# New gates for the row gathers, and one table lookup moved ahead of the first products

## What was changed

The gates of the last 21 gathers (numbers 41 to 61) change. The preparation of lookup 11 and the lookup 10 itself move ahead of the first tile's units, so the counts 41 to 44 now come from lookup 10 and 45 to 48 from the first tile's units. With the new gates no gather waits for a count in the middle of the first three tiles' units: the waits are for counts in the lookups and layers, or for the last count of a tile's units (48, 56, 64). ScalarE finishes the one-hot of lookup 10 before it copies the result of lookup 9.

```diff
     PROGRESS_AT = [0, 0, 0, 0, 1, 2, 3, 4, 5, 7, 8, 9, 10, 12, 13, 14, 15, 16, 17, 18, 20,
                    21, 22, 23, 24, 25, 26, 27, 28, 29, 30, 31, 32, 33, 34, 35, 36, 37, 38, 39, 40,
-                   42, 43, 44, 45, 47, 48, 49, 51, 52, 53, 54, 56, 56, 58, 58, 60, 61, 62, 63, 64, 66]
+                   41, 42, 43, 48, 49, 50, 51, 56, 56, 57, 58, 59, 59, 64, 64, 65, 65, 66, 66, 67, 67]
...
-        steps = units(0) + [("write", 0), ("prepare", FP - 1), ("pick", FP - 2)] + quads(9, 10) + [("pick", FP - 1)]
+        steps = [("prepare", FP - 1), ("pick", FP - 2)] + units(0) + [("write", 0)] + quads(9, 10) + [("pick", FP - 1)]
         steps += quads(10, 12) + [("read", 0)] + units(1) + [("write", 1), ("layer1", 0)] + quads(12, 13)
...
                 make_last_hot(x + 1)
-                if x + 1 < FP - LATE:
-                    finish_last_hot(x + 1)
+                finish_last_hot(x + 1)
                 pick_copy(x)
-                if x + 1 == FP - LATE:
-                    finish_last_hot(x + 1)
```

## What the kernel has to compute

```python
e = jnp.stack([tbl_0[ids[:, 0]], ..., tbl_26[ids[:, 26]]], axis=1)
z = jnp.einsum('bnd,bmd->bnm', e, e)[:, i, j]      # i, j = triu_indices(27, k=1)
h = jnp.concatenate([z.reshape(512, -1), dense_ctx], axis=1)
h = jnp.maximum(h @ W_top1 + b_top1, 0.0)
h = jnp.maximum(h @ W_top2 + b_top2, 0.0)
y = h @ W_top3
```

## Where the time went without the edit

| what | value |
|---|---|
| measured time, median (range of 3 runs) | 118.95 us (118.67 to 119.74) |
| profiled execution, its span | 119.14 us, 117.3 us |
| TensorE busy | 101.3 us (86%) |
| VectorE busy | 74.1 us (63%) |
| ScalarE busy | 70.6 us (60%) |
| GpSimd busy | 64.8 us (55%) |
| chain that ended last | PE 62%, DMA 13%, issue 11%, POOL 7%, ACT 5% |

### Profiler output for the unedited kernel

How to read it: one execution, slowest core, us unless ns; L and a number is a source line. 1 busy time by engine, 2 the same in 40 slices (tenths; PEclk the granted TensorE clock), 3 DMA queues, 4 the chain that set the end, 5 groups by cost and what they waited for, 6 DMA issues and landing times.

```text
span 117.3 us, 2384 instructions
## 1 busy us (share of the span) xinstructions
PE 101.3 (86%) x959; PEld 83.6 (71%) x959; DVE 74.1 (63%) x82; ACT 70.6 (60%) x101; POOL 64.8 (55%) x74
## 2 busy tenths in 40 slices
PE   4976999999599996399997898977797799999693
PEld 4935878668486874277885796966785697899590
DVE  3199999999999954999890595023232342752330
ACT  5199978999999934999969449223320353052021
POOL 2277756777367755676586567473665363007100
PEclk9999999999999999855999999999999999999999
DMA  2999897678885569328436115671165125325300
GB/s 43 285 367 244 234 313 252 254 194 272 272 201 226 216 215 257 117 60 220 172 96 263 49 49 196 114 219 28 51 200 102 27 89 167 47 81 109 28 1 0
DMA packets 14424, 18.57 MB, mean 158 GB/s; under 512 B 8720, under 2 KB 9812, under 8 KB 14414
## 3 DMA queue, kind: packets, MB, share of 16 engines
q1 hardware_dynamic: 10276, 13.03, 36.2%
q0 software_dynamic: 2112, 4.13, 13.4%
q10 hardware_dynamic: 2026, 1.27, 4.0%
HBM read 16.65 MB, written 1.77 MB: 157 GB/s over the span
## 4 chain that ended last, share of the span: by engine, by line
PE 62%; DMA 13%; issue 11%; POOL 7%; ACT 5%; SPq 0%; DVE 0%; ACTq 0%
PE psG L399 32%; PE psG L420 13%; POOL rows L359 7%; DMA rows<-in_tbl,ids_sb 5%; PE psG L453 5%; PE psT L376 4%; DMA pick_ids<-in_picked_ids 4%; PE psH L399 3%; PE psH L470 2%; DMA last_pair_grams<-gram 2%; DMA zT<-last_pair_grams 2%; ACT hot L649 2%; PE psH L482 2%; ACT hot L656 1%; ACT parts L641 0%
## 5 line engine op out<-in xcount | busy, mean ns | idle before, releaser
L359 POOL DMA_INDIRECT rows<-in_tbl,ids_sb x62 | 61.1, 986 | 34.9 <-issue 14.2
L399 PE MATMUL psG<-hot,parts 128*128 128x512 f32 (+1 forms) x196 | 51.2, 413 | 5.2 <-issue 4.2
L399 PEld LDWEIGHTS psG<-hot,parts 128*128 128x128 f32 x196 | 36.9, 199 | 16.3 <-issue 5.9
L545 DVE TENSOR_TENSOR hot<-pick_ids,psH 128x1536 fp32r<-128x1536 int32 (+3 forms) x24 | 41.7, 1779 | 6.7 <-DMA pick_ids<-in_picked_ids 3.4
L649 ACT ACTIVATE hot<-pick_ids,row_no 128x512 fp32r<-128x512 int32 (+1 forms) x31 | 19.8, 698 | 3.2 <-DMA pick_ids<-in_picked_ids 2.5
L420 PE MATMUL psG<-ET 128*54 128x54 f32 x496 | 15.7, 215 | 4.2 <-issue 4.1
L420 PEld LDWEIGHTS psG<-ET 128*54 128x54 f32 x496 | 14.0, 130 | 6.4 <-issue 6.1
L663 ACT COPY gram<-psG 128x432 f32<-128x432 f32 (+1 forms) x8 | 7.0, 869 | 17.6 <-PE psG L420 16.9
L552 DVE TENSOR_TENSOR parts<-table,parts 128x512 fp32r<-128x512 f32 (+1 forms) x24 | 17.1, 751 | 0.0
L560 DVE COPY gram<-psG 128x432 f32<-128x432 f32 x8 | 7.3, 914 | 12.8 <-PE psG L420 7.0
L656 ACT ACTIVATE hot<-hot 128x1536 fp32r<-128x1536 f32 (+2 forms) x12 | 15.1, 1255 | 0.3
(11 more groups left out here) (43 smaller groups left out, 50.2 us busy)
## 6 DMA issues: line engine op xcount, KB each, us to landing
table<-in_tbl SPq DMA_DIRECT2D x6, 640.0 KB
table<-in_tbl SPq DMA_DIRECT2D x6, 512.0 KB
pick_ids<-in_picked_ids SPq DMA_DIRECT2D x11, 256.0 KB
rows<-in_tbl,ids_sb POOLq DMA_INDIRECT x62
w_sb<-in_w SPq DMA_DIRECT2D x1, 768.0 KB
pair_grams<-gram SPq DMA_DIRECT2D x3, 216.0 KB
pair_grams<-gram ACTq DMA_DIRECT2D x3, 216.0 KB
w_sb<-in_w SPq DMA_DIRECT2D x1, 512.0 KB
```

Of the source, the lines that this page charges most:

```text
L359: pool.indirect_dma_start(out=rows[:, n % RING, x, :], out_offset=None, in_=gathered_tables[f], in_offset=bass.IndirectOffsetOnAxis(ap=ids ...
L399: last = pe.matmul(picked_psum(k), parts[:, k % 2, x, c, :], hot[:, k % 2, c, looked_up(k)], start=x == 0 and c == 0, stop=x == 1 and c == ...
L545: dve.tensor_tensor(hot[:, k % 2, first:end, looked_up(k)], pick_ids[:, k % TABLES, looked_up(k)].unsqueeze(1).to_broadcast(shape), number ...
```

## Measured

The kernel became slower: 125.0 us (median of 10, 123.60 to 127.14) against 119.28 us (median of 10, 118.67 to 120.73) measured beside it. The one shown here is 2.5 us above the median, so its losses exaggerate.

What follows compares the result with a forecast made beforehand. TensorE was taken to set the pace from 62 us and the gathers near the end. The last landing 1.1 us later, plus 1.3 us for a possible clock fall before the last products, gave 121.3 us, range 118.2 to 125.0.

Steps and rivals of the forecast that it cites:

- gathers are what stalls the products: First three tiles' pairs of product units: gathers beside them stall them, 17.2 - 10.5 = 6.7 us beyond three fourth pairs.
- I take most of this stall, as an estimate three quarters or 5.0 us, to go once they are held.: First three tiles' product pairs: holding the gathers frees 5.0 of 6.7 us, so the gate at count 64 opens earlier.
- the lookup moved ahead for something that only fills a wait: Lookup ten, before the first product unit: it only fills a short wait that the 6.7 us sum already has.
- the queue of eight: Behind the gate at count 64: eight gathers wait for 64 to 67, the last landing 11.5 us after that gate.
- the forecast landing (100.4 us): Last gather, before the last tile's products: 93.9 - 5.0 + 11.5 = 100.4 us against 99.3 before, 1.1 us later.
- what comes behind the landing: Last tile's products: a clock fall before them could cost up to 3.5 us; put at 1.3 us.
- the case that gathers are not what stalls the products: Rival for the products' stall: the eight gathers cost nearly 6 us, about 125 us in all; no chance given.

## Review

### Why the prediction was wrong

**The main cause.** The kernel became slower (125.0 us against 119.28 us, a ratio of 1.0445) because its last eight gathers are issued one behind the other after the third tile's products, and the last tile's products, with all that follows them, hang on the last of these gathers. From their gate, which opened at 92.5 us, to the last landing at 103.73 us it was 11.2 us, where before it was 5.4 us, and the gate opened only 1.4 us earlier than before. GpSimd's wait for the products rose from 6.3 to 10.4 us, and its last gather started at 101.53 us in place of 96.78 us, 4.75 us later. The rest of the span's 8.4 us in this profile, 3.7 us, was lost behind that gather.

With only the gates of the last eight gathers changed, the kernel took 126.41 us (124.81 us at least) against 120.65 us. There the third tile's products ended 1.6 us earlier than before (92.70 against 94.29 us), and yet the last gather started 4.5 us later, again with 11.2 us from gate to landing: the gathers behind the products set the end. The gates cost, not the order: with the new order of work and the old gates the kernel took 121.55 us against 120.65 us (ratio 1.006, interval 1.001 to 1.010). With everything but these eight gates it took 125.01 us, by another way: gathers held earlier ran beside the third tile's products, six of them in a row, and these took 11.04 us in place of 3.41 us undisturbed and ended at 98.91 us. So a gather held at one place runs later in a row with others, and either TensorE waits for that row at the end, or the row runs beside a tile's products and stalls them.

**Right: gathers are what stalls the products.** The prediction read this off one tile's pair of product units without gathers (3.5 us against 5.4 to 5.9 us). The runs bear it out: a first or third tile's pair that had no gather beside it until its last 0.12 us took 3.41 us in two kernels, and a pair beside which 22 gathers were issued without waiting took 33.98 us.

**The step that failed: "I take most of this stall, as an estimate three quarters or 5.0 us, to go once they are held."** The stall is what the first three tiles' pairs take beyond an undisturbed one, and its 5.0 us were to open the gate of the last eight gathers 5.0 us earlier. The gate opened 1.4 us earlier (92.5 against 93.9 us). The first three pairs took 18.07 us in place of 16.45 us, so in this execution 1.6 us came on top. The second and third pair gave back 5.72 - 3.73 = 2.0 and 5.91 - 4.26 = 1.65 us, but the first grew by 5.3 us, from 4.82 to 10.08 us.

Three gathers were not held there at all. The counts 41 to 43 now come from lookup 10, ahead of the pair, and the gathers gated on them started at 64.81, 66.08 and 67.33 us, inside the pair that began at 62.60 us, since GpSimd was still issuing earlier gathers until 62.79 us. The prediction took the lookup moved ahead for something that only fills a wait, and did not set these gathers at 1.25 us each against it. Behind them the clock fell to 0.50, which is about 1.7 us of the first pair. In the kernel with the last eight gates put back, whose gates up to there are the same, the first pair took 6.32 us at full clock. With that the three pairs would come to 14.31 us, 2.1 us less than before, which is still far from 5.0 us.

That the gate opened earlier at all was luck in the two executions shown, and no work of the held gathers: the transposes behind lookup 9 began at 58.36 us in place of 61.63 us, and the clock stayed at 1.00 where the execution of before had 0.51 for 6 us. The kernel with only the last eight gates changed, which keeps the old order of work, had 1.00 in these 6 us too.

**Right: the queue of eight.** The prediction had 11.5 us from the gate of the last eight gathers to their last landing. The trace has 103.73 - 92.5 = 11.2 us, and the kernel with these eight gates alone has 11.2 us too. Nearly all of the distance between the forecast landing (100.4 us) and the true one is the stall that did not go.

**A term that was too small: what comes behind the landing.** The prediction put 1.3 us there, for a fall of the clock at one chance in three to one in two. In this trace TensorE, busy only 0.88 of the 4.81 us from 96.19 to 101.00 us, was then granted 0.50 of the clock up to the last pair and 0.64 in it, and the pair took 5.07 us in place of 3.41 us. From the landing to that pair it was 3.9 us in place of 1.5 us, since transposes recorded at 96.03 us reached VectorE only at 104.36 us, and the last transposes wait for its copy; a delay of that kind was not in the prediction. Together that is 4.1 us, in an execution 2.5 us longer than the median one. With the last eight gates changed alone, in an execution of 124.94 us, the last pair had its full clock and 3.41 us, and only the late copy cost: 2.8 us from the landing to the pair, 1.3 us more than before. So 1.3 us came about there without the fall of the clock in the last products that it was put down for. What a median execution of the changed kernel loses behind the landing isn't shown.

**A price that came out by the wrong reason.** The prediction named about 125 us for the case that gathers are not what stalls the products. They are, and the time was 125.0 us all the same, since the stall that went from two pairs came back in the first. That the figure fits is luck.

### What to carry to other kernels

Gates that keep one engine's work away from another's are worth only what they free less what the held work costs later: list where each held piece will run, at its own rate, and look whether that is again beside the work to be protected, or ahead of the end. When the last consumer hangs on a serial queue (62 gathers at 1.25 us), an idle microsecond of that queue may fall on the critical path, even if the engine is only 55% busy: here it did where eight gathers were left for the end. And keep some gates: with the last 21 gathers issued without waiting for TensorE, the kernel took 143.16 us.

### What the hardware showed that was not expected

- Product matmuls (128 partitions by 54 columns) nearly stop while GpSimd issues gathers without a break: a pair took 33.98 us with 22 gathers beside it, 3.41 us with none. From 69 us on, 28 of the 34 us, the clock was at 0.50. Four gathers beside a pair, in part kept apart by gates, cost 1.4 to 2.5 us at full clock. Lookup matmuls, some 0.2 us each, lost far less: 20 of them took 4.07 us in the kernel after with gathers beside them nearly all the time, and 3.75 us with none. The products also ask for more instructions in the same time (128 matmuls and as many weight loads in 3.41 us), and whether their shape or that number makes them stall wasn't tried.
- It isn't the data: with 16 bytes for each row in place of 512 a gather took the same 0.94 us, and the second and third tile's pairs 5.69 and 6.08 us against 5.72 and 5.91 us. The Trainium skill, page "DMA: Bandwidth & Descriptors", section "SWDGE vs HWDGE vs iDMA", says that a GpSimd core computes the descriptors of such a DMA in software and writes them into rings in SBUF; the unchanged 0.94 us agrees with a cost for each gather and not for each byte. Which part of the issue holds TensorE up stays open; the stall also outlasted the last issue by 4.3 us (89.92 to 94.21 us) in the kernel without late gates.
- While eight gathers were issued in a row, other engines went on 6.0 us (ScalarE) and 7.7 us (VectorE) after the recorded end of the matmuls that they waited for; with the last eight gates changed alone VectorE's delay was 7.7 us as well (transposes recorded until 96.52 us, copied from 104.23 us). Whether the counts travel late or the matmuls end later than recorded isn't shown.
